# Probabilities times values as two row tiles of 64 keys, each with its own PSUM bank

## The edit

Each W matmul of 128 rows (both head halves) and 36 value columns becomes two, one over rows 0 to 63 and one over rows 64 to 127. Each has the 18 value columns of its own half, so the zeros of `vb` are no longer read. The results of half g go to bank g of the slot. VectorE reads them from the two banks, and writes `on` in the same order as before.

```diff
             def N_(it, _, n):
-                o = psS[n % NSLOT][:, 0:2 * VB].rearrange("p (c j v) -> p c j v", j=2, v=VW)
+                o = psS[n % NSLOT][:, :].rearrange("p (g w) -> p g w", g=2)[:, :, 0:VB]\
+                    .rearrange("p g (c j v) -> p g c j v", j=2, v=VW)
                 dve.wait_ge(*done(it, pved, n + 1))
-                dve.reciprocal(rd[:, n % 2, :], o[:, :, :, DK]).then_inc(inverted.sem, 1)
+                dve.reciprocal(rd[:, n % 2, :].rearrange("p (g c j) -> p g c j", g=2, j=2), o[:, :, :, :, DK])\
+                    .then_inc(inverted.sem, 1)
...
                     dve.tensor_tensor(
-                        out=on[r, n % 2, :, :].rearrange("p b (c d) -> p (b c) d", d=DK), in0=o[r, :, jj, 0:DK],
-                        in1=rd[r, n % 2, :].rearrange("p (c j) -> p c j", j=2)[:, :, jj].unsqueeze(2)
-                        .broadcast_to([64, 16, DK]), op=MUL).then_inc(normed.sem, 1)
+                        out=on[r, n % 2, :, :].rearrange("p b (t g d) -> p g (b t) d", g=2, d=DK),
+                        in0=o[r, :, :, jj, 0:DK],
+                        in1=rd[r, n % 2, :].rearrange("p (g c j) -> p g c j", g=2, j=2)[:, :, :, jj].unsqueeze(3)
+                        .broadcast_to([64, 2, 8, DK]), op=MUL).then_inc(normed.sem, 1)
...
             def W_(it, _, n):
...
                 for c in range(2):
                     for t in range(NJJ):
-                        last = pe.matmul(psS[n % NSLOT][:, VB * c + 36 * t:VB * c + 36 * t + 36],
-                                         pr[:, n % 2, c, P * t:P * t + P],
-                                         vb[k % 3][:, 2 * i + c, :, 2 * t:2 * t + 2, :]
-                                         .rearrange("p g j v -> p g (j v)"), start=True, stop=True)
+                        o = 18 * (NJJ * c + t)
+                        for g in range(2):
+                            rows = slice(64 * g, 64 * g + 64)
+                            last = pe.matmul(psS[n % NSLOT][:, 512 * g + o:512 * g + o + 18],
+                                             pr[rows, n % 2, c, P * t:P * t + P],
+                                             vb[k % 3][rows, 2 * i + c, g, 2 * t:2 * t + 2, :]
+                                             .rearrange("p j v -> p (j v)"), start=True, stop=True)
                 last.then_inc(pved.sem, 1)
```

## What the kernel has to compute

```python
scores = jnp.einsum('bhqd,bhkd->bhqk', q, k) / math.sqrt(D_K)   # D_K = 8
scores = jnp.where(mask == 0, NEG, scores)                      # in the first two
attn = jax.nn.softmax(scores, axis=-1)
out = jnp.einsum('bhqk,bhkd->bhqd', attn, v)                    # 64 keys for each head and sequence
```

## The kernel as it stood

| | before |
|---|---|
| time, median of 3 runs | 1521.37 us |
| span of the profiled execution | 1515.0 us |
| TensorE matmul busy | 1303.5 us (86%), 6063 instructions |
| TensorE weight load busy | 771.2 us (51%), 6063 instructions |
| VectorE busy | 913.4 us (60%) |
| ScalarE busy | 498.9 us (33%) |
| GpSimd busy | 314.6 us (21%) |
| mean granted TensorE clock | 0.886 |
| chain of waits by engine | TensorE 57%, VectorE 20%, issue 14% |

### Its profile

The page is one execution under the profiler, slowest core; times in us unless marked ns, Lnnn a source line. Parts: engine busy times, 40 slices in busy tenths (PEclk is TensorE's granted clock), DMA queues, the critical chain, the costliest instruction groups (busy, mean ns, idle before and its releaser), DMA issues.

```text
span 1515.0 us, 20694 instructions
## 1 busy us (share of the span) xinstructions
PE 1303.5 (86%) x6063; PEld 771.2 (51%) x6063; DVE 913.4 (60%) x2528; ACT 498.9 (33%) x879; POOL 314.6 (21%) x292
## 2 busy tenths in 40 slices
PE   1889988988898897888988998898889999788898
PEld 0444455555554454554654445545555445545566
DVE  1566656775567636876566555676556654577653
ACT  0333233334342233333433223333434213333252
POOL 4123222110123213111022222211112321221100
PEclk9999798899999779898999669888999967989899
DMA  4100001000100001000000000100010000010000
GB/s 131 36 8 4 4 8 32 8 8 1 37 8 4 5 1 35 12 8 1 15 23 8 4 4 8 32 8 8 1 37 8 4 4 1 12 28 15 1 1 14
DMA packets 33896, 22.17 MB, mean 15 GB/s; under 512 B 9200, under 2 KB 29424, under 8 KB 33776
## 3 DMA queue, kind: packets, MB, share of 16 engines
q1 hardware_dynamic: 33776, 20.70, 5.3%
HBM read 11.51 MB, written 2.36 MB: 9 GB/s over the span
## 4 chain that ended last, share of the span: by engine, by line
PE 57%; DVE 20%; issue 14%; POOL 3%; SPq 2%; ACT 2%; DMA 1%; DVEq 0%; POOLq 0%; ACTq 0%
PE psS L1174 13%; PE psS L1205 10%; DVE rmax L924 4%; PE psS L1263 4%; PE psS L1193 4%; PE psS L1269 4%; DVE tr L919 3%; PE psT L1217 3%; PE psG L1149 2%; PE psS L1244 2%; PE psG L1226 2%; DVE on L954 2%; PE psT L1188 2%; PE psS L1180 2%; DVE rd L949 2%
## 5 line engine op out<-in xcount | busy, mean ns | idle before, releaser
L1174 PE MATMUL psS<-qd,kst 128*128 128x512 f32 x512 | 330.8, 733 | 16.4 <-DVE qd L932 6.3
L1205 PEld LDWEIGHTS psS<-vb,pr 128*128 128x128 f32 x2048 | 270.7, 210 | 51.5 <-issue 28.2
L625 POOL TENSOR_TENSOR dd<-heads_eq,m 64x512 bf16<-64x512 bf16 x128 | 132.6, 1036 | 758.6 <-DVE m L942 758.6
L919 DVE STREAM_TRANSPOSE tr<-psS 128x512 f32<-128x512 f32 x256 | 183.2, 716 | 157.4 <-PE psS L1180 71.8
L1205 PE MATMUL psS<-vb,pr 128*128 128x36 f32 x2048 | 272.5, 293 | 4.0 <-ACT pr L711 3.8
L722 ACT ACTIVATE o<-psT 64x128 f32<-64x128 f32 x256 | 68.8, 269 | 500.3 <-PE psT L1217 497.2
L924 DVE TENSOR_REDUCE rmax<-tr 128x32 f32<-128x1024 f32 x128 | 156.1, 1220 | 4.4
L711 ACT ACTIVATE pr<-psS 128x1024 f32<-128x1024 f32 x128 | 131.1, 1025 | 27.0 <-PE psS L1193 25.0
L1069 DVE SCALAR_TENSOR_TENSOR acc<-psS,wsel,acc 128x128 f32<-128x128 f32 x252 | 70.8, 344 | 103.1 <-PE psS L1269 103.0
L1269 PEld LDWEIGHTS psS<-e,eht 128*128 128x128 f32 x1008 | 120.9, 193 | 22.6 <-issue 21.0
L1174 PEld LDWEIGHTS psS<-qd,kst 128*128 128x128 f32 x512 | 90.3, 219 | 65.3 <-issue 50.7
(11 more groups left out here) (171 smaller groups left out, 1421.4 us busy)
## 6 DMA issues: line engine op xcount, KB each, us to landing
qd<-qt SPq DMA_DIRECT2D x160, 32.0 KB, 2.0
xt<-in_x SPq DMA_DIRECT2D x9, 256.0 KB, 3.1
ct<-in_ctx SPq DMA_DIRECT2D x9, 256.0 KB, 3.4
pm_int<-in_mask_Bx1x1xS_if SPq DMA_DIRECT2D x9, 256.0 KB, 3.6
out<-acc SPq DMA_DIRECT2D x9, 256.0 KB, 2.3
qd<-qt SPq DMA_DIRECT2D x96, 16.0 KB, 1.8
e<-in_L_ffn_fw SPq DMA_DIRECT2D x1, 1024.0 KB, 5.8
w<-in_L_xattn_ff_w SPq DMA_DIRECT2D x2, 256.0 KB, 5.0
```

What stands on the lines that cost most here:

```text
L625: pool.tensor_tensor(out=dd[:, n % 2, :].rearrange("p (c q) -> p c q", q=32), in0=heads_eq[:, :].unsqueeze(2).broadcast_to([64, 16, 32]), ...
L919: dve.transpose(tr[:, 512 * c:512 * c + 512], psS[n % NSLOT][:, 512 * c:512 * c + 512])\
L1174: last = pe.matmul(dst, kst[k % 2][:, b, :, :].rearrange("p g k -> p (g k)"), qd[k % 2][:, :, S * b:S * b + S], start=True, stop=a > 1)
L1205: last = pe.matmul(psS[n % NSLOT][:, VB * c + 36 * t:VB * c + 36 * t + 36], pr[:, n % 2, c, P * t:P * t + P], vb[k % 3][:, 2 * i + c, :, 2 ...
```

## Measured

New time over old: 1.0585, so slower.

| | before | after |
|---|---|---|
| time, median | 1521.82 us (4 runs, 1520.53 to 1535.19) | 1618.49 us (4 runs, 1606.86 to 1645.23) |
| ratio | | 1.0585, 95% interval 1.0504 to 1.0666 |
| span of the profiled execution | 1515.0 us | 1606.7 us |
| mean granted TensorE clock | 0.886 | 0.822 |
| TensorE matmul busy | 1303.5 us | 1421.2 us |

The run of 1645.23 us was disturbed and is left out of the ratio; this is why it is lower than the quotient of the medians. The kernel is slower by some 6%.

The account below looks back on a forecast made before the run. The prediction took the product's weight loads to bind it, with 152 us (10%) on the chain of waits. Overlapping loads and VectorE's reads added nothing and switches 17 us on the chain, giving 1538 us, range 1500 to 1700 us.

Parts of the forecast that it names:

- The loads bind, the moved columns don't: In the product of probabilities and values, repeated 128-column weight loads set its 1.71 us; 18 moved columns for 36 don't bind.
- The loads of the two halves overlap, 6 in 10: Loads into the upper and lower 64 array rows run side by side, keeping the product at 1.71 us; about 6 in 10.
- Two switches cost 0.22 us for each product, 17 us on the chain: Switching between full and half height around each product costs some 0.11 us each way: 28 us, about 60% on the chain.
- VectorE reads two banks for the price of one: VectorE reads the product's results from two banks with the same number of elements, counted as no added time.
- The sum, 1538 us: Whole kernel: overlapping loads keep the product's length and only the switches add time, 17 us on the chain, giving 1538 us.
- loads in a row: Slower case: the product's half-height loads run one after the other, it takes 3.4 us, and the kernel ends near 1690 us.
- the division by a clock of 0.89: All products' time taken as 128 x 1.71 / 0.89 = 246 us, of which 152 us, about 60%, lie on the chain.
- Moved columns fall from 36 to 18, which doesn't bind: In each product matmul, halving the moved columns was taken not to bind, as the 107 ns load pairs set the length.
- The way to a faster kernel, by half-height loads of half the length: 64-row float32 loads take half the time and overlap, saving 0.85 us per product: near 1465 us, or 1500; faster 0.22.

## Review

### Why the kernel became slower, and what the prediction had right and wrong

**The main cause.** The changed kernel lost most of its time because TensorE was granted its full clock less often: 0.822 on average for 0.886 before, that is 572 us at 1.2 GHz for 345 us. The clock fell because each weight load of the product of probabilities and values now has half as many multiplications beside it, 18 moved columns in place of 36. Halving the moved columns alone, in the kernel before, with no row tile at all (the second half's heads then get the first half's results), took the clock to 0.824 and the time from 1524.3 to 1577.0 us (ratio 1.0368, 1.0249 to 1.0488). Giving the row tiles their 36 columns back, of which 18 are multiplied with zeros, brought the clock back to 0.882 and the time from 1604.8 to 1545.4 us. With 36 columns over the lower 64 rows alone the clock was 0.825, so it goes with rows times columns and not with the columns alone. Doubling the columns of the kernel before raised the clock to 0.934 and made it faster, 1474.7 us. The zeros that the change got rid of had cost no time, since the load of 107 ns outlasts them, but they had kept the clock up. Why the chip grants its clock so isn't shown; the seven kernels show only that it does.

**The second cause.** What remains with the columns given back, 1545.4 us against 1524.8 us, is the going between full-height and half-height work around the product: 1.89 for 1.71 us of product and 0.23 for 0.12 us of the transpose behind it. Behind a mask matmul of 64 rows, where no height changes in front of it, the product takes 1.69 us after the change, and 1.91 us in the kernel before, where one does. With only the lower half computed, in 16 loads, the product took the same 1.90 us, so the number of loads isn't what costs. Together, 53 us and 20.5 us make 73 to 74 us, of 80 measured (1604.8 against 1524.8 us). The parts depend on the order: the changed kernel stands 28 us above the one with 18 full-height columns, and 59 us above the tiles with 36. At the lower clock the going between heights takes longer, 0.40 us for 0.29. The Trainium skill says in "TensorEngine Tiling (Array Packing)", Key Properties, that changing the tiling mode drains TensorE. The 0.29 us around a product between full-height work, and the 1.69 us behind 64-row work, agree with it.

Step by step:

- *The loads bind, the moved columns don't.* Right for the product by itself: with 18, 36 or 72 columns at full height it took 1.69, 1.71 and 1.74 us at the full clock.
- *The loads of the two halves overlap, 6 in 10.* They do: 32 loads in 1.89 us. One after the other they would have needed 3.4 us. The Trainium skill, in the same section of "TensorEngine Tiling (Array Packing)", says that different tiles can carry out weight loads and matmuls in parallel; the trace agrees.
- *Two switches cost 0.22 us for each product, 17 us on the chain.* The mechanism was right, and the sum came out near by two errors that cancel. The way in costs 0.18 us and not 0.11, but 36 of the 128 products already stood behind mask matmuls of 64 rows or one and paid it before the change (1.91 us for 1.71). By the lengths in the traces some 28 us of TensorE time remain, as forecast, and with the columns given back 20.5 us were left, with some 10 us of doubt.
- *VectorE reads two banks for the price of one.* Right: reciprocal 357 ns and multiplication 289 ns in both kernels.
- *The sum, 1538 us.* Wrong: 1618.5 us were measured. They lie inside the range of 1500 to 1700 us by luck, since it had been made wide for loads in a row, a thing that didn't happen. The step that failed is the division by a clock of 0.89, as if it were given. The clock is a result of the work, and the change altered it. This term was missing, and it was worth 53 to 59 us, over three times the 17 us that were counted. "Moved columns fall from 36 to 18, which doesn't bind" was judged for the length of the product alone; for the kernel it was the costliest part of the change.
- *The way to a faster kernel, by half-height loads of half the length.* It didn't come: the loads kept their length, 209 ns on average for 64 rows at a mean clock of 0.882 and 210 ns for 128 rows at 0.886.

Why the loss lies where it does is seen in a stretch of the attention cores after the change. Windows, columns as above (us, busy time and count of PE, PEld, DVE, ACT, POOL, clock, DMA share, GB/s):

```profile
560.00:570.00 10.00, 10.00 (x49) 6.42 (x50) 4.30 (x9) 1.56 (x3) 1.03 (x1) 0.50 0.00 0
570.00:580.00 10.00, 10.00 (x44) 5.02 (x43) 5.57 (x17) 1.14 (x3) 2.05 (x2) 0.50 0.00 0
580.00:590.00 10.00, 10.00 (x46) 5.07 (x45) 5.48 (x14) 1.40 (x4) 2.10 (x2) 0.50 0.01 2
```

And the chain in and behind it:

```profile
550.24 2.91 DVE qd L932
553.14 0.04 issue
553.19 2.07 PE psS L1177 x2
...
581.90 3.53 PE psS L1211 x32
585.43 0.33 PE psT L1191
...
592.28 0.43 PE psS L1183
592.71 1.06 PE psG L1244 x2
593.76 1.89 PE psS L1211 x32
```

The chain stands 2.9 us at VectorE at 550 us, where TensorE is busy for 2.28 of 4 us. In this wait its clock fell, and it stayed at half until about 592.5 us, although TensorE is busy for 38.00 of 38 us from 554 to 592 us. It rose after that, just before a feed-forward matmul of 512 columns (L1244) begins; what made it rise isn't shown. In the kernel before, the stretch that begins with the same wait (506 us) was at half clock until 526 us, and again from 529 to 546 us, with a product at the full clock at 547.52 us. The changed kernel, too, had been at half clock from 531 to 548 us already, before this wait. In the changed kernel the scores, which take 0.86 us for a matmul at the full clock and 1.71 us at half, are the largest entry of the chain in this stretch, and they pay for the thinner product. The Trainium skill, "TensorE: Matmul & The Clock Gate", Part 1, says that the clock is set by how busy TensorE has been recently. By the busy time of the profile the trace doesn't bear this out: these windows have TensorE busy for 10.00 of 10 us at a granted clock of 0.50. In the seven kernels run here the mean clock went with rows times moved columns.

### What to carry to other kernels

Where the granted clock is below 1, count it as a term: a change that leaves every instruction as long as it was, but multiplies less beside each weight load, can slow all of TensorE's work, as halving the columns alone did here (1577.0 for 1524.3 us). In this kernel, where the product is bound by its weight loads, the columns moved under the load were nearly free up to 72 (1.74 for 1.71 us), and taking zeros out of them gained nothing; putting more in gained 3.5%. The row tiles ran their loads side by side, but two half-height loads took the time of one full-height load, so they gained nothing either, and going from full to half height and back cost about 0.3 us at the full clock.

### What the runs showed of the hardware

- The mean granted clock of the whole kernel followed rows times columns of its load-bound product: 0.824, 0.825 and 0.822 where 128 x 18, 64 x 36 or twice 64 x 18 were moved with the loads, 0.886 and 0.882 at 128 x 36 and twice 64 x 36, 0.934 and 0.942 at 128 x 72 and twice 64 x 72.
- Useless work made the kernel faster: 72 columns for 36 gave 1474.7 us for 1524.8 us.
- TensorE stayed at half clock for 38 us on end (554 to 592 us) while its records show it busy throughout.
- A product of 32 half-height loads behind full-height or single-row work took 1.89 us, and 1.69 us behind a 64-row matmul; a full-height one took 1.71 us behind full-height work and 1.91 us behind a 64-row or single-row matmul.
- Two float32 loads of 64 rows into the two halves of the array together took the time of one of 128 rows: 32 in 1.69 us where no height changed in front of them, for 16 in 1.71 us. Into one half alone 16 took 1.90 us, as 32 into both did (1.89), with a change of height in front of each.
